# A four-layer gated cross-attention program: the late part's clearing, low weight parts, normalisation and sigmoid rearranged over the engines, and three products of the identity ahead of each turning

## The chip, the cores and the metric

The program runs on all eight cores of one Trainium2 chip. Each core has five engines that follow instruction lists of their own and meet through semaphores: PE (TensorE), DVE (VectorE), ACT (ScalarE), POOL (GpSimd) and SP (SyncE, which issues transfers). The metric is the device time of one execution in microseconds (us), that of the slowest core.

## The reference, cut to what matters

`x` holds 64 sequences of 128 rows and 128 features, the context 77 rows for each sequence. Eight steps add to `x`, each on a layer norm of it:

```python
x = x + tanh(g_xattn[l]) * attention_l(layernorm(x), ctx, ...)      # l = 0..3
x = x + tanh(g_ffn[l])   * ffn_l(layernorm(x), ...)
```

The change lies in what follows layer 1's attention:

```python
# ffn1: quantised; both amax are maxima over all of x and of hidden
hidden = gelu(quantize_a16(x) @ W_in_sim + b_in)
out = quantize_a16(hidden) @ W_out_sim + b_out
# attention 2: 16 heads of 8 features
attn = softmax(q @ k.T / sqrt(8) + (1 - mask) * -1e9)
out = (attn * group_prob[:, None]) @ v @ wo + bo
# ffn2: 8 experts of 128 hidden features
inh = sigmoid(x @ Wr / temperature)
dist = abs(inh - 1 / e)
w = exp(-dist / 0.1) * (inh >= lower) * (inh <= upper)   # where all are zero: two best of exp(-dist / 0.3)
out = sum_e w_e / sum(w) * ((silu(x @ Wg_e) * (x @ Wu_e)) @ Wd_e)
# attention 3: 16 heads, masked, no group_prob
# ffn3: 8 experts of 512 hidden features, the two best by x @ Wg + bg, softmax of the two
out = sum_e cw_e * (relu(x @ W1_e + b1_e) @ W2_e + b2_e)
```

## The kernel before, in words

**Tiling.** A group is T = 4 sequences, 128x512 elements with features or rows on the partitions. Since ffn1's quantisation needs maxima over all sequences, every core computes layers 0 and 1 for all 16 groups, up to ffn1's own part. From there on a core works on its own two groups alone, A and B: this late part, some 415 us of the 2001, is written by the class `Late` (L2502–2985), with one function for each engine (`pe`, `act`, `pool`, `dve`). The order of the instructions on each engine is the order of the calls there, written out by hand; engines wait for one another by counts of semaphores only.

**An attention of the late part** (`Attention`, L694–937) goes in halves: one half is eight of the 16 heads of one sequence, so a group has eight halves. `first_half` runs over A's, `second_half` over B's; both name the step `i` = 0 to 7. Turnings are counted 0 to 15 in attention 2 and 16 to 31 in attention 3. For each half PE forms the scores of the half two ahead (`pe_scores`, L785, L788), DVE subtracts the maximum (`dve_softmax`, L914, L920), ACT takes the exponential (L840), DVE sums and inverts (`dve_sums`, L925, L928), POOL multiplies by the group's probabilities in attention 2 (`pool_weight_probs`, L876) and by the inverse (`pool_normalise`, L885), and PE turns the eight heads (`pe_turn`, L800), which ACT copies (L847). After every second half `pe_attend` (L812) multiplies by the values. The values lie in `a.va`, two buffers of 77x2048 with zeros outside each head's own columns. They are cleared by two memsets of POOL (L2810, L2811) as soon as ffn1's scale of x is known (`scale_x`).

**ffn1's end** (`QuantFfn`, L2058–2300). ACT copies the turned x (L2202, L2205), DVE quantises in two steps a group (L2246, L2249), PE multiplies (L2156), ACT applies gelu (L2197); then the hidden values are quantised and PE multiplies by `W_out` (L2170). DVE adds the result to x for A and then B (`residual`, L2274), marks the stage as done, and only then takes A's statistics for attention 2.

**Products in three parts.** Products of ffn2 and ffn3 (L1066–1068, L2389–2391) take a high and a low part of each operand. The high part is a rounded copy, the low part the difference. For ffn2's weights ACT makes the high parts (`act_high`, L1410) at i = 5 of attention 2's first half and POOL the two low parts (`pool_low`, L1419, L1420) at i = 6. For ffn3's weights, in four pieces of 128x1024, ACT makes the high ones (L2408) at i = 0 to 3 and POOL the low ones (`pool_low`, L2432) at i = 4 to 7 of attention 3's second half. For x's parts DVE casts (L1267, L2474) and subtracts (L1269, L2476).

**ffn2.** Eight chunks c = 0 to 7 for A and then for B. PE forms gate and up (`pe_up`) and two chunks later the down product (`pe_down`, L1088); POOL multiplies the hidden values by the routing weights (`pool_weigh`, L1399). The routing goes PE logits (L1055), ACT sigmoid and two exponentials (`act_score`, L1128–1131), DVE distance, zone, fallback and weights (L1221–1260), PE (L1061). B's layer norm and routing are placed between A's chunks.

## Time and profile before

| | |
|---|---|
| median of three runs | 2001.86 us (1999.88 to 2002.89) |
| the profiled execution | 2002.71 us |
| its span, core 2 (slowest) | 2000.9 us |
| spans of the eight cores | 1982.9 to 2000.9 us |
| mean granted clock | 0.959 to 0.968 |
| busy shares on core 2: PE, DVE, ACT, POOL | 93%, 65%, 56%, 32% |

Rows come from one execution and, where nothing else is said, from core 2. The granted clock is a share of TensorE's 2.4 GHz; its levels are 1.0 and 0.5 (1.2 GHz), and a number between is a mean. In brackets stands how long an engine had been idle and what ended that. Turnings 0, 8, 15, 16, 24 and 31 begin on core 2 at 1685.9, 1719.1, 1747.2, 1816.5, 1852.3 and 1880.3 us.

### The profile page before, as it was taken

How to read it: one execution, taken by the hardware profiler on the slowest of the kernel's cores; microseconds unless marked ns; L12 is line 12 of the kernel's file. 1: busy time of each engine (PE TensorE's matmuls, PEld its weight loads, DVE VectorE, ACT ScalarE, POOL GpSimd, SP SyncE). 2: the span in 40 equal slices, each digit the busy share in tenths (PEclk: the TensorE clock that was granted, in tenths of full speed). 3: DMA queues.
4: the chain of work that ended last, by engine and by line, in shares of the span. 5: the costliest groups of instructions: out<-in, count | busy, mean ns of one | idle time of the engine just before them, and what ended most of it. 6: DMA issues, size and time to landing. Idle time of an engine off the chain costs nothing. (4 is left out here: it accounts for less than half of the span.)

```text
span 2000.9 us, 48155 instructions; the slowest of 8 cores (1982.9 to 2000.9 us)
## 1 busy us (share of the span) xinstructions
PE 1855.3 (93%) x19574; PEld 1434.4 (72%) x19574; DVE 1305.4 (65%) x3579; ACT 1111.2 (56%) x1661; POOL 644.7 (32%) x656
## 2 busy tenths in 40 slices
PE   5999999969999999799999999999999697878899
PEld 2666666657888888577777777777777444566698
DVE  2677777656666664666776777777776587755553
ACT  2555555534444443477777777777777393533421
POOL 3122222104445544422333333333332204744400
PEclk9999999979999999899999999999999897887899
DMA  7000000006554453000000000000000000031000
GB/s 208 9 9 9 12 9 9 3 31 123 107 106 87 87 104 68 10 8 5 5 5 5 5 5 5 5 5 5 5 2 1 22 21 5 1 127 43 1 6 6
DMA packets 33027, 64.56 MB, mean 32 GB/s; under 512 B 5465, under 2 KB 10184, under 8 KB 32296
## 3 DMA queue, kind: packets, MB, share of 16 engines
q1 hardware_dynamic: 31712, 61.11, 12.9%
q8 instruction: 157, 2.57, 0.6%
q14 instruction: 62, 0.51, 0.1%
q10 hardware_dynamic: 1096, 0.37, 0.1%
HBM read 60.39 MB, written 1.08 MB: 31 GB/s over the span
## 5 line engine op out<-in xcount | busy, mean ns | idle before, releaser
L1835 POOL TENSOR_TENSOR sb_arena<-sb_arena 128x1024 f32<-128x1024 f32 x64 | 122.1, 1908 | 440.7 <-DVE sb_arena L1919 440.7
L1171 POOL TENSOR_TENSOR sb_arena<-sb_arena 128x512 f32<-128x512 f32 x128 | 165.4, 1302 | 172.2 <-DVE sb_arena L1281 119.5
L1907 DVE TENSOR_REDUCE sb_arena<-sb_arena 77x16 f32<-77x1024 f32 (+1 forms) x128 | 154.2, 1205 | 70.0 <-ACT sb_arena L1696 49.7
L1281 DVE TENSOR_TENSOR sb_arena<-sb_arena,psum 128x512 f32<-128x512 f32 x144 | 97.5, 685 | 139.7 <-PE psum L1068 91.3
L1530 PE MATMUL psum<-sb_rounded 128*77 128x512 f32 (+1 forms) x384 | 182.8, 476 | 3.9 <-DVE sb_rounded L1900 3.9
L540 ACT ACTIVATE sb_arena<-psum 77x1024 f32<-77x1024 f32 x128 | 131.0, 1024 | 94.4 <-PE psum L427 94.4
L1144 ACT ACTIVATE sb_arena<-psum 128x512 f32<-128x512 f32 x144 | 86.1, 598 | 165.0 <-PE psum L1068 161.9
L1088 PEld LDWEIGHTS psum<-sb_f_down,sb_arena 128*128 128x128 f32 x1152 | 149.4, 191 | 15.9 <-POOL sb_arena L1171 5.2
L235 POOL TENSOR_TENSOR sb_ln_ve<-sb_ln_mom,sb_eps 128x4 f32<-128x4 f32 x72 | 20.5, 285 | 426.9 <-DVE sb_ln_mom L229 426.9
L1088 PE MATMUL psum<-sb_f_down,sb_arena 128*128 128x128 f32 x1152 | 152.1, 275 | 1.7 <-POOL sb_arena L1171 1.6
L1532 PE MATMUL psum<-sb_rounded 128*77 128x512 f32 (+1 forms) x384 | 152.3, 397 | 0.0
L1531 PE MATMUL psum<-sb_rounded 128*77 128x512 f32 (+1 forms) x384 | 152.3, 396 | 0.0
L1066 PE MATMUL psum<-sb_rounded 128*128 128x512 f32 x320 | 141.1, 441 | 0.0
L1578 PEld LDWEIGHTS psum<-sb_arena 128*128 128x128 f32 x1024 | 121.4, 191 | 14.2 <-issue 10.5
L1578 PE MATMUL psum<-sb_arena 128*128 128x128 f32 x1024 | 126.7, 277 | 1.2 <-ACT sb_arena L1718 1.2
L1068 PE MATMUL psum<-sb_rounded 128*128 128x512 f32 x320 | 127.9, 400 | 0.0
L1067 PE MATMUL psum<-sb_rounded 128*128 128x512 f32 x320 | 126.9, 397 | 0.0
L625 DVE TENSOR_REDUCE sb_arena<-psum 128x8 f32<-128x616 f32 x128 | 101.4, 792 | 35.6 <-PE psum L407 35.6
L407 PE MATMUL psum<-sb_arena 32*128 32x308 f32 x512 | 104.2, 482 | 5.6 <-DVE sb_arena L625 5.6
L243 DVE TENSOR_SCALAR sb_arena<-sb_x,sb_ln_mom,sb_ln_rstd 128x128 f32<-128x128 f32 x228 | 87.7, 447 | 14.9 <-POOL sb_ln_rstd L237 14.9
L1927 DVE TENSOR_TENSOR sb_arena<-psum,sb_arena 77x1024 f32<-77x1024 f32 x64 | 78.1, 1221 | 24.6 <-PE psum L1532 19.6
L1530 PEld LDWEIGHTS psum<-sb_rounded 128*77 128x77 f32 (+1 forms) x384 | 61.8, 161 | 41.1 <-issue 19.7
(315 smaller groups left out, 4473.7 us busy)
## 6 DMA issues: line engine op xcount, KB each, us to landing
sb_arena<-f_spread SPq DMA_DIRECT2D x32, 1024.0 KB
sb_arena<-in_ctx_T_dram SPq DMA_DIRECT2D x16, 154.0 KB, 2.2
sb_arena<-in_ctx_tok_dram SPq DMA_DIRECT2D x16, 154.0 KB
sb_x<-in_x_dram SPq DMA_DIRECT2D x2, 1216.0 KB, 19.2
sb_x_wide<-f_spread SPq DMA_DIRECT2D x4, 512.0 KB, 5.9
sb_arena<-f_spread SPq DMA_DIRECT2D x4, 512.0 KB, 7.6
sb_x_wide<-in_f_w_dram SPq DMA_DIRECT2D x1, 2048.0 KB, 12.9
sb_x<-in_f_w_dram SPq DMA_DIRECT2D x4, 512.0 KB, 5.6
```

What stands on the lines that cost most here:

```text
L540: act.activation(a.pT[m % 2][:, 2 * hf:2 * hf + 2, :], k.psum[0:S, a.ST[2 * hf]:a.ST[2 * hf] + 2, :], ACT.Exp).then_inc(s["exp"], 1)
L1066: pe.matmul(out, high, f.xh[g.u], start=True, stop=False)
L1067: pe.matmul(out, high, f.xl[g.u], start=False, stop=False)
L1068: return pe.matmul(out, low, f.xh[g.u], start=False, stop=True)
L1088: last = pe.matmul(k.bank(f.Y)[:, t * P:(t + 1) * P], f.h[c % f.ring][:, t * P:(t + 1) * P], w.down[:, c, :], start=(c == 0 and t == 0), s ...
L1171: pool.tensor_tensor(f.h[c % f.ring], f.prod[c % 2], f.spread[g.u][:, c, :], ALU.mult).then_inc(s["h"], 1)
L1530: pe.matmul(bank, high[:, own], w_high[:, cols], start=True, stop=False)
L1531: pe.matmul(bank, high[:, own], w_low[:, cols], start=False, stop=False)
L1532: last = pe.matmul(bank, low[:, own], w_high[:, cols], start=False, stop=True)
L1578: last = pe.matmul(k.bank(f.O)[:, b * P:(b + 1) * P], f.qts[:, p, :], f.ms[:, p, :], start=(p == 0), stop=(p == f.pairs - 1))
L1835: pool.tensor_tensor(q, q, f.inv[1].unsqueeze(2).broadcast_to([P, HEADS, f.hd]), ALU.mult).then_inc(s["qn"], 1)
L1907: dve.tensor_reduce(f.ss[j][0:n], f.sq[j][0:n].rearrange("p (h d) -> p h d", h=HEADS), AX, ALU.add).then_inc(s["ss" + e], 1)
```

## The change

1. *Clearing.* `a.va` is cleared by ACT (`act_zeros`: two copies of a column times zero), after the copies of the turned x and ahead of ffn1's first gelu, and no longer by POOL. The buffers of the attention are laid out anew, so that this can happen while ffn1 still runs.
2. *ffn1's end.* A's statistics stand between the two residuals; PE, ACT, POOL and DVE no longer wait for the stage's mark.
3. *Low parts of weights.* ffn2's: high parts ahead of attention 2, low parts on DVE at i = 4 and 6 of its first half. ffn3's: high parts at i = 6, 7 of attention 3's first half and 0, 1 of the second; low parts on POOL at i = 0, 2 and on DVE at i = 1, 3 of the second half.
4. *Sigmoid* as 1 / (1 + exp(−x / temperature)): one exponential on ACT, an addition and a reciprocal on DVE.
5. *Group B in ffn2*: its steps come one chunk later on PE, ACT and DVE, and on POOL `ln_rstd` of B stands behind the second weighing of A.
6. *Products.* `pe_turn` issues IDLE = 3 products of the identity with itself (128x128 by 128x128, fp32) ahead of each turning. They write columns that the turning overwrites.

```diff
@@ Attention @@
+    IDLE = 3
...
     def pe_turn(a, pe, w, g, i):
         src = a.pg[i % 2] if w.fside else a.sm[i % 4]
+        wait(pe, s["pT"], 2 * n - 1)
+        for _ in range(a.IDLE):
+            pe.matmul(k.bank(a.PT[0])[:, 0:P], k.ident[:], k.ident[:], start=True, stop=True)
         pe.wait_ge(s["norm"], n + 1)
...
+    def act_zeros(a, act):
+        for u in range(2):
+            last = act.activation(a.va[u].rearrange("s t h c -> s (t h c)"),
+                                  a.k.ident[0:S, 0:1].broadcast_to([S, T * HEADS * ROWS]), ACT.Copy, scale=0.0)
+        last.then_inc(a.s["zeros"], 1)
@@ routing of ffn2, ACT and DVE @@
-            act.activation(f.inh[g.u], logits, ACT.Sigmoid, scale=w.inv_temp[:]).then_inc(s["score"], 1)
+            act.activation(f.inh[g.u], logits, ACT.Exp, scale=w.minus_inv_temp[:]).then_inc(s["score"], 1)
...
+        dve.tensor_scalar(f.cw[u], f.inh[u], 1.0, None, ALU.add).then_inc(s["dist"], 1)
+        dve.wait_ge(s["dist"], 4 * g.n + 1)
+        dve.reciprocal(f.inh[u], f.cw[u]).then_inc(s["dist"], 1)
+        dve.wait_ge(s["dist"], 4 * g.n + 2)
@@ low parts of ffn2's weights @@
-    def pool_low(f, pool):
-        pool.wait_ge(f.s["high_w"], 3)
-        pool.tensor_tensor(f.gate_l, f.gate, f.gate_h, ALU.subtract)
-        pool.tensor_tensor(f.up_l, f.up, f.up_h, ALU.subtract).then_inc(f.s["high_w"], 1)
+    def dve_low(f, dve, part):
+        dve.wait_ge(f.s["high_w"], 3)
+        low, whole, high = ((f.gate_l, f.gate, f.gate_h), (f.up_l, f.up, f.up_h))[part]
+        ins = dve.tensor_tensor(low, whole, high, ALU.subtract)
+        if part == 1:
+            ins.then_inc(f.s["high_w"], 1)
@@ QuantFfn, ACT and DVE @@
         k.weights_in(act, f.stage)
+        f.late.attention.act_zeros(act)
         act.wait_ge(s["scale_x"], 5)
...
-        for g in k.own():
-            residual(g)
+        residual(k.own()[0])
+        dve.wait_ge(s["added"], 1)
+        k.ln_stats(dve, k.own()[0], k.ln_first("attn2"))
+        residual(k.own()[1])
         dve.wait_ge(s["added"], k.OWN)
-        dve.sem_inc(k.s_stage, 1)
@@ Late.pe, ffn2 @@
-            if c == 2:
+            if c == 3:
                 pe.wait_ge(s["yt"], w2.G0 + 2)
                 f.pe_prepare(pe, B, 0)
-            elif c == 3:
+            elif c == 4:
                 f.pe_prepare(pe, B, 1)
-            elif c == 7:
-                f.pe_prepare(pe, B, 2)
...
+            if c == 0:
+                f.pe_prepare(pe, B, 2)
@@ Late.act @@
-                elif i == 5 and w is w2:
-                    f.act_high(act)
+                elif i >= 6 and w is w3:
+                    e.act_high(act, i - 6)
...
-                if i < e.PIECES and w is w3:
-                    e.act_high(act, i)
+                if i < 2 and w is w3:
+                    e.act_high(act, i + 2)
...
         k.weights_in(act, w2.stage)
+        f.act_high(act)
@@ Late.pool @@
-                if i == 6 and w is w2:
-                    f.pool_low(pool)
...
-                if i >= 4 and w is w3:
-                    e.pool_low(pool, i - 4)
-        pool.wait_ge(l.quant.s["scale_x"], 5)
-        pool.memset(a.va[0], 0.0)
-        pool.memset(a.va[1], 0.0).then_inc(a.s["zeros"], 1)
+                if i in (0, 2) and w is w3:
+                    e.low(pool, i)
...
-        k.ln_rstd(pool, B, k.ln_first(f.w.stage) + 1)
         for c in range(8):
             f.pool_weigh(pool, A, c)
+            if c == 1:
+                k.ln_rstd(pool, B, k.ln_first(f.w.stage) + 1)
@@ Late.dve @@
+                elif i in (4, 6) and w is w2:
+                    f.dve_low(dve, i // 2 - 2)
...
+                if i in (1, 3) and w is w3:
+                    e.low(dve, i)
...
-        apply(B, f.w.stage)
         for c in range(2, 8):
             f.dve_hidden(dve, A, c)
-            if c == 3:
+            if c == 2:
+                apply(B, f.w.stage)
+            elif c == 4:
                 f.dve_parts(dve, B)
                 f.dve_route_distance(dve, B)
```

Three places of the order show what moves. The first is PE at attention 2's first turning. Before: the scores of a half (L785, L788), the turning (L800) and the next scores.

```order
L788 MATMUL psum<-sb_arena,sb_ident_b 128x308 x2
L800 MATMUL psum<-sb_ident,sb_arena 77x128 [waits at_pT,at_norm]
L800 MATMUL psum<-sb_ident,sb_arena 77x128 x3
L800 MATMUL psum<-sb_ident,sb_arena 77x128 [waits at_pT]
L800 MATMUL psum<-sb_ident,sb_arena 77x128 x3
L785 MATMUL psum<-sb_arena 128x308 [waits at_sub]
```

With the change (scores are L787 and L790, the turning L805, the products L800):

```order
L790 MATMUL psum<-sb_arena,sb_ident_b 128x308 x2
L800 MATMUL psum<-sb_ident 128x128 [waits at_pT]
L800 MATMUL psum<-sb_ident 128x128 x2
L805 MATMUL psum<-sb_ident,sb_arena 77x128 [waits at_pT,at_norm]
L805 MATMUL psum<-sb_ident,sb_arena 77x128 x3
L805 MATMUL psum<-sb_ident,sb_arena 77x128 [waits at_pT]
L805 MATMUL psum<-sb_ident,sb_arena 77x128 x3
L787 MATMUL psum<-sb_arena 128x308 [waits at_sub]
```

Three products stand ahead of the turning, behind a wait for a bank that is free and ahead of the wait for POOL's normalisation.

The second is POOL at the end of attention 2's first half. Before, with the weighing of half 8 (L876, third row), the two low parts, and the normalisation of half 8 (L885):

```order
L876 TENSOR_TENSOR sb_arena<-sb_arena,sb_x 128x616 [waits at_turned,at_exp]
L885 TENSOR_TENSOR sb_arena<-sb_arena 128x616 [waits at_rden,at_pg]
L876 TENSOR_TENSOR sb_arena<-sb_arena,sb_x 128x616 [waits at_turned,at_exp]
L1419 TENSOR_TENSOR sb_rounded<-sb_x_wide,sb_rounded 128x1024 [waits f02_high_w]
L1420 TENSOR_TENSOR sb_rounded<-sb_x_wide,sb_rounded 128x1024
L885 TENSOR_TENSOR sb_arena<-sb_arena 128x616 [waits at_rden,at_pg]
L876 TENSOR_TENSOR sb_arena<-sb_arena,sb_x 128x616 [waits at_turned,at_exp]
L885 TENSOR_TENSOR sb_arena<-sb_arena 128x616 [waits at_rden,at_pg]
```

With the change (weighing L888, normalisation L897):

```order
L888 TENSOR_TENSOR sb_arena<-sb_arena,sb_x 128x616 [waits at_turned,at_exp]
L897 TENSOR_TENSOR sb_arena<-sb_arena 128x616 [waits at_rden,at_pg]
L888 TENSOR_TENSOR sb_arena<-sb_arena,sb_x 128x616 [waits at_turned,at_exp]
L897 TENSOR_TENSOR sb_arena<-sb_arena 128x616 [waits at_rden,at_pg]
L888 TENSOR_TENSOR sb_arena<-sb_arena,sb_x 128x616 [waits at_turned,at_exp]
L897 TENSOR_TENSOR sb_arena<-sb_arena 128x616 [waits at_rden,at_pg]
```

The two parts are gone from between a weighing and a normalisation.

The third is POOL at the end of attention 3. Before, from the norm's reciprocal root (L237) on, with the normalisations (L885) and the four low parts (L2432):

```order
L237 TENSOR_TENSOR sb_ln_rstd<-sb_ln_ve,sb_minus_half 128x4 [waits ln_var_eps]
L885 TENSOR_TENSOR sb_arena<-sb_arena 128x616 [waits at_rden] x2
L2432 TENSOR_TENSOR sb_rounded<-sb_x,sb_rounded 128x1024 [waits f3_w1_h]
L885 TENSOR_TENSOR sb_arena<-sb_arena 128x616 [waits at_rden]
L2432 TENSOR_TENSOR sb_rounded<-sb_x,sb_rounded 128x1024 [waits f3_w1_h]
L885 TENSOR_TENSOR sb_arena<-sb_arena 128x616 [waits at_rden]
L2432 TENSOR_TENSOR sb_rounded<-sb_x,sb_rounded 128x1024 [waits f3_w1_h] x2
```

With the change (normalisations L897, low parts L2456):

```order
L897 TENSOR_TENSOR sb_arena<-sb_arena 128x616 [waits at_rden] x4
L2456 TENSOR_TENSOR sb_rounded<-sb_x,sb_rounded 128x1024 [waits f3_w1_h]
L897 TENSOR_TENSOR sb_arena<-sb_arena 128x616 [waits at_rden]
L880 TENSOR_TENSOR sb_x<-sb_x,sb_arena 128x512 [waits at_yt]
L897 TENSOR_TENSOR sb_arena<-sb_arena 128x616 [waits at_rden]
L235 TENSOR_TENSOR sb_ln_ve<-sb_ln_mom,sb_eps 128x4 [waits ln_moments]
L237 TENSOR_TENSOR sb_ln_rstd<-sb_ln_ve,sb_minus_half 128x4 [waits ln_var_eps]
L2456 TENSOR_TENSOR sb_rounded<-sb_x,sb_rounded 128x1024 [waits f3_w1_h]
L897 TENSOR_TENSOR sb_arena<-sb_arena 128x616 [waits at_rden] x4
```

Two low parts are left on POOL, both ahead of the last four normalisations.

## Rows read from the trace of the kernel before

**Rows 1.** Spans and granted clock of the cores: the slowest core.

```profile
core 2: 2000.9 us, clock 0.959
```

**Rows 2.** Windows, core 2: length, busy PE, PEld, DVE, ACT, POOL, clock, DMA, GB/s.

```profile
1685.90:1719.10 33.20, 25.41 (x225) 16.95 (x225) 21.88 (x38) 17.72 (x29) 27.84 (x23) 0.86 0.01 1
1719.10:1748.10 29.00, 25.96 (x243) 19.50 (x243) 21.75 (x50) 16.17 (x28) 20.57 (x17) 0.76 0.01 2
1748.10:1816.50 68.40, 53.27 (x321) 43.41 (x319) 38.95 (x122) 23.01 (x35) 28.75 (x28) 0.89 0.33 108
1816.50:1852.30 35.80, 34.07 (x225) 22.67 (x226) 21.90 (x47) 15.37 (x27) 14.33 (x15) 0.64 0.08 31
1852.30:1885.00 32.70, 22.82 (x244) 16.87 (x242) 24.39 (x64) 18.12 (x30) 20.17 (x14) 0.87 0.01 2
```

**Rows 3.** Windows, core 6: its turnings 16 to 24.

```profile
1806.20:1834.70 28.50, 25.60 (x224) 17.08 (x225) 21.46 (x47) 15.21 (x26) 14.29 (x15) 0.88 0.10 36
```

**Rows 4.** Timeline, core 2, around the clearing: start, us, engine, line, operation, [idle before].

```profile
1592.55 2.11 DVE L2246 TENSOR_SCALAR sb_arena<-sb_x,sb_arena 128x512 f32<-128x512 f32 x1
...
1592.57 1.80 POOL L2810 MEMSET sb_arena<- 77x2048 f32 x1 [0.49 <-DVE sb_arena L2283]
...
1596.60 0.47 DVE L2246 TENSOR_SCALAR sb_arena<-sb_x,sb_arena 128x512 f32<-128x512 f32 x1
...
1596.82 6.46 PE L2156 MATMUL psum<-sb_x,sb_arena 128*128 128x512 f32 x11 [5.35 <-DVE sb_x L2249]
...
1598.99 0.78 ACT L2197 ACTIVATE sb_arena<-psum,sb_f_bin,sb_arena 128x512 f32<-128x512 f32 x1 [7.68 <-PE psum L2156]
```

**Rows 5.** Groups of instructions: an ACT copy of 2048 columns (mean ns).

```profile
L1749 ACT ACTIVATE sb_arena<-sb_arena 128x2048 f32<-128x2048 f32 x15 | 28.8, 1917 | 0.2
```

**Rows 6.** Timeline, core 2: the two residuals.

```profile
1667.42 1.40 DVE L2274 SCALAR_TENSOR_TENSOR sb_x<-psum,sb_arena,sb_x 128x512 f32<-128x512 f32 x2
```

**Rows 7.** Timeline, core 2: POOL's low part and turning 8.

```profile
1713.21 2.35 POOL L1419 TENSOR_TENSOR sb_rounded<-sb_x_wide,sb_rounded 128x1024 fp32r<-128x1024 f32 x1
...
1719.08 1.99 PE L800 MATMUL psum<-sb_ident,sb_arena 128*77 128x128 f32 x8 [5.75 <-POOL sb_arena L885]
```

**Rows 8.** One line's instructions: DVE's part of 128x1152 (ns).

```profile
L1308 DVE TENSOR_TENSOR sb_rounded<-sb_arena,sb_rounded x1: 1357/1357/1357, 445.5 to 445.5; 128x1152 fp32r<-128x1152 f32 x1
```

**Rows 9.** Timeline, core 2: casts with and without POOL beside them, last layer's start.

```profile
1767.26 0.42 DVE L1267 CAST sb_rounded<-sb_arena 128x512 fp32r<-128x512 f32 x1
...
1872.89 2.54 DVE L2474 CAST sb_rounded<-sb_arena 128x512 fp32r<-128x512 f32 x1
...
1880.31 1.99 PE L800 MATMUL psum<-sb_ident,sb_arena 128*77 128x128 f32 x8 [3.71 <-POOL sb_arena L885]
...
1884.96 0.76 PE L2389 MATMUL psum<-sb_rounded 128*128 128x512 f32 x1 [2.66 <-issue]
```

**Rows 10.** Timeline, core 2: ACT's load of the sigmoid's table and its use.

```profile
1742.86 1.28 ACT L1128 ACT_TABLE_LOAD   x1
...
1744.15 0.29 ACT L1128 ACTIVATE sb_arena<-psum,sb_f_inv_temp 128x32 f32<-128x32 f32 x1
```

**Rows 11.** Timeline, core 2: group B's normalisation and A's first down product.

```profile
1758.40 0.20 POOL L235 TENSOR_TENSOR sb_ln_ve<-sb_ln_mom,sb_eps 128x4 f32<-128x4 f32 x1 [1.40 <-DVE sb_ln_mom L229]
...
1758.68 1.03 POOL L237 TENSOR_TENSOR sb_ln_rstd<-sb_ln_ve,sb_minus_half 128x4 f32<-128x4 f32 x1
...
1761.09 2.04 PE L1088 MATMUL psum<-sb_f_down,sb_x 128*128 128x128 f32 x8 [4.77 <-POOL sb_x L1399]
```

**Rows 12.** Chain of waits, core 2, last layer: four down products at either level.

```profile
1891.30 1.71 PE psum L2400 x8
...
1893.94 0.89 PE psum L2400 x8
```

**Rows 13.** Waits of PE, core 2, 1656 to 1890: us in total, times, longest.

```profile
PE psum L800 <- POOL sb_arena L885: 20.3, 10, 5.7
```

**Rows 14.** Windows, core 2: a stretch without a gap on PE.

```profile
1835.40:1849.00 13.60, 13.60 (x96) 8.72 (x98) 6.46 (x11) 6.07 (x10) 3.37 (x4) 0.50 0.00 0
```

55 lines of the change are left out of this document (27 added, 28 removed).

## The prediction

> **What bounds the kernel now.** I read the clocks and spans of the cores first, then busy times by stage, then for each edit the timeline around the operation it moves. Only the last fifth of the program is touched, from the start of layer 1's feed-forward on the own groups to the end, some 415 us of core 2, which is the slowest core, so that every microsecond on its path is one of the metric [rows 1]. The table by stage [rows 2] shows that PE is busy in most of each attention half and yet not all of it (25.4 of 33.2 us, then 26.0 of 29.0, then 34.1 of 35.8). Its clock is granted in part: 0.86, 0.76 and 0.64. The stage of 35.8 us is the telling one. Core 6 does the same eight turnings in 28.5 us at 0.88 [rows 3]. The 7.3 us between them is what the low level of the clock (1.2 of 2.4 GHz) costs there. So two kinds of gain are open: waits at single places where PE stands still for another engine, and clock. The waits can be read off; the clock can't.
>
> **Clearing of the values' buffers.** Two memsets of POOL run just as DVE quantises. DVE's first step takes 2.11 us beside them and the same step four lines later 0.47 [rows 4]. PE's first product of the stage has been idle for 5.35 us and waits for DVE's steps. There are two such steps beside the two memsets, so 2 x 1.64 = 3.3 us; I take −3.2. On ACT the clearing costs two copies of 77x2048. The form 128x2048 takes 1.92 [rows 5], so 3.8 us. ACT stood idle for 7.68 us before its gelu at 1598.99 [rows 4], that is from 1591.3. With the stage 3.2 earlier the gelu is due at 1595.8, and the copies end at 1595.1: covered, with 0.6 to spare. Without that cover it costs up to 3.8. Bounds −3.3 to +0.5.
>
> **The end of layer 1's feed-forward.** Both residuals take 1.40 us as a pair [rows 6] ahead of A's statistics; now one of them stands behind them: −0.7 at most, and −0.6 taken. Removing the stage's begin waits frees engines that have nothing ready: 0.
>
> **Low parts of the gated layer's weights.** POOL's first of two takes 2.35 us and starts at 1713.21, with the second right behind it; only then comes the normalisation, and PE's turning at 1719.08 has been idle for 5.75 us [rows 7]. POOL is rid of 2 x 2.35 = 4.7, of which I count 4.6 for PE, since POOL's next operand (DVE's reciprocal) was ready before. DVE gets two parts of 128x1024. Its 128x1152 takes 1.36 [rows 8], so 1.2 each when alone. A two-input operation beside a busy POOL can be stretched: the cast at 1872.89, which runs beside a low part of POOL, takes 2.54, and a cast of the same form at 1767.26 0.42, so 2.1 more [rows 9]. Each part then costs 1.2 to 3.3. DVE is busy for 21.9 of 33.2 us in this stage [rows 2], so part of both lies beside PE's and ACT's steps. I take +1.5 for the two (bounds 0 and 6.6), nearest to the row of DVE alone, because POOL is now lighter. Net −3.1. The high parts on ACT move ahead of the attention, where ACT waits for PE: 0.
>
> The Trainium skill (SBUF — State Buffer, Who interferes with whom) says that a VectorE instruction with both inputs in SBUF contends with a GpSimd instruction that reads SBUF, and that the one that comes later is blocked for the whole of the other. By that rule each of the four parts on DVE would be late by up to one POOL instruction, or make one late, and the saving of this edit and of the next but two would shrink. The rows agree that the lock exists (the cast above); whether it falls on these places they don't show, and it is one of the rivals.
>
> **Sigmoid as an exponential.** ACT loads the sigmoid's table for 1.28 us at 1742.86 and applies it at 1744.15, right behind [rows 10]; then the exponential's table comes back. The routing waits for the first of these loads only; the second ran beside DVE's work in part. Two small DVE operations (0.2 each) are added: −1.3 + 0.4 = −0.9. For B the loads lie beside products: 0. Bounds −2.2 (both loads on the path) and +0.4.
>
> The Trainium skill (ScalarE: Activation LUTs, What ACT_TABLE_LOAD costs) puts a switch of tables at about 2.66 us, a drain of about 1.38 included. The row shows the next activation directly behind the 1.28 us load, so the row decides here; by the page the term would be −2.3.
>
> **Order of group B in the gated layer.** PE waited 4.77 us at 1761.09 for POOL's first weighing of A [rows 11], which stood behind the two steps of B's reciprocal root: 1.40 us of waiting for the moments, 0.20 and 1.03 us of work, 2.6 in all. Moving these behind the second weighing frees at most that. In exchange B's routing starts and ends one chunk later. I take −1.0. Bounds −2.6, and the same amount on the other side, +2.6, when B's combination arrives late.
>
> **Low parts of the last layer's weights.** The last turning waits 3.71 us for POOL, behind it the first product of the layer waits another 2.66 [rows 9], both for the row of four low parts on POOL at the end of the second half. They are now spread over i = 0 to 3, two on POOL and two on DVE. The 2.66 goes; of the 3.71 the stretch of the cast goes, 2.1. DVE's two parts cost as above, +1.5. Net −3.3; bounds −6.3 and +1.9 (both parts stretched fully).
>
> **Three products ahead of each turning.** 32 turnings, 96 products. Four products of that kind take 0.89 us at the full level and 1.71 at the low one [rows 12], so three cost 0.67 or 1.28, and all of them 21.4 or 41 us. Ahead of ten turnings PE is idle, 20.3 us in all [rows 13]; of these waits each can swallow one set, some 5.4 us after the edits above have taken the longest. Two sets more fall into waits of PE elsewhere. In the rest, where PE was idle for less than 0.67 between steps, a set costs part of itself, because the chain ACT–DVE–POOL and not PE alone paces the halves (PE idle 7.8 of 33.2, 3.0 of 29.0, 1.7 of 35.8, 9.9 of 32.7 us in rows 2). I take +12 (bounds 5 and 21.4).
>
> Against that stands the clock. What the products do is keep PE busy where it stood still. In this trace the level falls after waits: the stage that begins with the 5.75 us wait runs at 0.76, and the last layer begins at the low level after waits of 3.71 and 2.66 (four products 1.71, two microseconds later 0.89, rows 12). If it stays up, core 2's stage of 35.8 falls towards core 6's 28.5, −7.3; the stage of 29.0 at 0.76 gives −3.9 (the low level holds in 2 x (1−0.76) = 0.48 of it, 14 us, and I take a little over half of those, 7.8 us, as PE's work that others wait for, halved); the last layer's first 8.5 us, nearly all PE's, give −3.8. Sum −15 (bounds 0, if the level stays as it is, and −22, below). Net −3 for the products.
>
> **Sum.** −3.2 −0.6 −3.1 −0.9 −1.0 −3.3 = −12.1, and with the products −15. The profiled execution took 2002.7 us, 0.8 above the median of 2001.9; from it 1987.7, and against the median **1987**.
>
> **Rivals.** Least settled is the clock. In favour of its staying low: for 13.6 us of the third attention half PE had no idle at all and the clock was 0.50 throughout [rows 14]. Products that fill gaps can't raise what was low without gaps.
> (a) *The level stays full nearly everywhere, the gated layer's 68.4 us at 0.89 among it.* Its low share, 0.22 of 68.4 us = 15 us, then gives half of PE's work back, about 7, and the products hide better by 2: 1987 − 9 = 1978.
> (b) *DVE becomes the bound.* The four parts are stretched to 3.3 us each, 13.2 rather than 3.0, of whose 10.2 more I let 2 hide, and move each half's softmax with them: 1987 + 8 = 1995.
> (c) *Slower: the products lie on PE's path and buy no clock.* Place: the turnings of both attentions, where PE is the busiest engine (34.1 of 35.8). Price: 16 to 21.4 us at the full level. Against it stand the 12.1 of the other edits: 2002.7 − 12.1 + 16 to 21.4 = 2007 to 2012. It decides from the point where the uncovered products cost 12.1 us more than the clock returns; with the products at +12 and no clock gain the kernel would stay where it is, 2003.
> That the products don't reach the chip, or don't act, gives 1990, the sum of the other edits; it lies in the forecast's range.
>
> **Chances.** Forecast 0.58; (a) 0.12; (b) 0.15; (c) 0.15. The measurement can tell about 0.2%, 4 us. Forecast and (a) are faster, of (b) two thirds (0.10), since nothing hidden and a later chain put it at 2000; of (c) 0.11 is slower and 0.04 the same. That makes faster 0.80, same 0.09, slower 0.11. The range of 8 in 10 is 1976 to 2000: down to (a) with its bounds, up through (b), with most of (c) left out.
>
> **What would show it.** Right: the first quantisation steps at 0.5 us and PE's wait of 5.35 near 2; no wait over 2 us ahead of turning 8 and turning 31; one sigmoid table load gone; core 2's third attention half at 31 us or less with a clock above 0.85 (28.5 plus the uncovered sets), and the last layer's first down products at 0.89. Wrong: that stage again at 0.64 and longer than 36 us (c); low parts on DVE of over 2.5 us with PE waiting for the normalisation behind them (b); a wait of ACT's gelu for the clearing; B's combination arriving after the products that need it. The prediction as a whole fails if the four attention halves together (130.7 us now) take longer than 130.

## The result and the profile after

The changed kernel takes **1992.2 us** (median of five, 1991.7 in its profiled execution) where the kernel before took 2001.9: a ratio of 0.9951 with a 95% interval of 0.9934 to 0.9967, 9.7 us less. Executions in which the cores of one die ran at a lower clock than those of the other, two of these five, count in no ratio. Forecast were 1987 and a range of 1976 to 2000: faster, as forecast, by two thirds of the 14.9 us. What follows shows that the sum came near with several of its terms wrong.

The cores' spans and clocks in the profiled execution of the change:

```profile
core 2: 1979.7 us, clock 0.972
core 3: 1989.9 us, clock 0.969
```

Core 2 was the slowest before with 2000.9 us [rows 1]; now core 3 is, with 1989.9, and the clock is 0.969 to 0.972 everywhere. The windows of core 3, by the same stages as in [rows 2] (turnings 0 to 8, 8 to 15 and the first product of the gated layer, to turning 16, to 24, to the last layer's first product), with the last layer as a sixth row:

```profile
1680.70:1712.20 31.50, 30.42 (x273) 22.85 (x274) 21.69 (x36) 15.14 (x27) 23.42 (x20) 0.90 0.01 1
1712.20:1741.60 29.40, 25.02 (x287) 19.69 (x285) 25.74 (x56) 13.68 (x27) 20.72 (x17) 1.00 0.01 2
1741.60:1813.90 72.30, 55.94 (x328) 45.91 (x325) 38.82 (x124) 21.71 (x34) 28.62 (x28) 0.85 0.27 100
1813.90:1845.30 31.40, 30.36 (x272) 22.79 (x273) 21.60 (x47) 16.37 (x28) 14.28 (x15) 0.90 0.12 42
1845.30:1877.60 32.30, 28.77 (x287) 22.96 (x285) 26.56 (x66) 16.24 (x28) 15.55 (x12) 0.84 0.01 2
1877.60:1989.90 112.30, 108.54 (x783) 99.01 (x780) 49.54 (x136) 25.22 (x39) 2.48 (x3) 1.00 0.02 6
```

Compared with core 2's rows of before, the first three clocks are 0.90, 1.00 and 0.85 for 0.86, 0.76 and 0.89; the stage that was 35.8 us at 0.64 is 31.4 at 0.90. The gated layer's stage has become longer, 72.3 us for 68.4, and at a lower clock.

One core says little about such stages, since each has its own stretches of low clock. So here is a table over all cores: from the start of the turnings and of the last layer's first product on each of the eight cores, the length of each stage, and the mean of the eight, in us. "Late part" is its sum, from ffn1's first product to the last instruction. The other kernels of the table are the experiments below.

```
                         ffn1   to t0  t0-8  t8-15 t15-16 t16-24 t24-31 t31-f3 ffn3   late part
before                   62.1   27.7   33.3  29.4  68.3   30.1   28.3   4.7    115.3  399.1
the change               61.8   27.5   31.5  28.5  71.4   30.9   30.6   1.1    112.5  395.8
idle0                    61.8   27.5   29.0  29.8  72.3   29.8   30.8   0.8    113.8  395.8
prod_only                61.9   27.6   35.7  30.8  68.2   31.1   27.6   4.7    115.6  403.1
gated_old                62.0   27.5   31.6  28.5  68.5   30.8   30.2   1.3    112.6  393.1
f2_pool                  62.2   27.5   35.8  31.2  71.3   31.4   30.7   1.1    112.5  403.8
f3_pool                  61.7   27.5   31.5  28.5  71.5   31.3   27.6   4.7    115.6  399.9
low_at4                  62.0   27.4   31.6  28.5  70.9   31.0   27.4   0.9    112.4  392.2
old_order_at4_again      62.4   27.5   31.7  28.5  68.9   30.9   27.4   0.9    112.3  390.5
not_first                62.6   27.5   29.2  28.7  68.5   30.8   27.4   1.1    112.4  388.3
zeros_pool               62.2   27.5   31.6  28.5  71.7   30.9   30.7   1.1    112.5  396.8
sigmoid_old              62.5   27.2   31.9  28.6  71.7   31.0   31.0   1.1    112.4  397.4
second_halves            65.2   27.3   30.7  28.7  69.6   32.3   27.7   1.2    112.5  395.2
```

The columns t0-8, t8-15, t16-24 and t24-31 are the first to the fourth half. "t15-16" is the gated layer's stage, "t31-f3" goes from turning 31 to the last layer's first product (L2413, before L2389), "ffn3" from there to the end. In `second_halves` two cores of one die took 73 to 74 us in ffn1, so that its sums stand for little.

The late part is 3.3 us shorter in the mean; the clearing, which lies ahead of it, gives 3.2 more; what is left of the 9.7 fits with the slowest core no longer being one that was caught at the low level (35.8 us in the third half where the mean of the eight was 30.1). In these two executions the mean of the eight spans fell by 7.5 us, from 1990.3 to 1982.8, and the slowest core was 10.6 us over that mean before and 7.1 after.

**Clearing.** The timeline of core 3, by the same columns as [rows 4]:

```profile
1588.62 3.70 ACT L832 ACTIVATE sb_arena<-sb_ident 77x2048 f32<-77x2048 f32 x2
...
1590.42 0.48 DVE L2269 TENSOR_SCALAR sb_arena<-sb_x,sb_arena 128x512 f32<-128x512 f32 x1
1590.94 0.43 DVE L2272 TENSOR_SCALAR sb_x<-sb_arena 128x512 f32<-128x512 f32 x1
...
1591.52 8.79 PE L2178 MATMUL psum<-sb_x,sb_arena 128*128 128x512 f32 x16 [2.17 <-DVE sb_x L2272]
...
1593.66 0.78 ACT L2219 ACTIVATE sb_arena<-psum,sb_f_bin,sb_arena 128x512 f32<-128x512 f32 x1 [1.34 <-PE psum L2178]
```

ACT's two copies take 3.70 us together, DVE's step 0.48 rather than 2.11, and PE's wait is 2.17 rather than 5.35 [rows 4]. ACT's copies end at 1592.3 and the gelu starts at 1593.66: covered.

**Low parts of the gated layer.** DVE's two parts and turning 8, core 3:

```profile
1699.71 1.27 DVE L1439 TENSOR_TENSOR sb_rounded<-sb_x_wide,sb_rounded 128x1024 fp32r<-128x1024 f32 x1
...
1708.19 1.28 DVE L1439 TENSOR_TENSOR sb_rounded<-sb_x_wide,sb_rounded 128x1024 fp32r<-128x1024 f32 x1
...
1712.18 1.04 PE L805 MATMUL psum<-sb_ident,sb_arena 128*77 128x128 f32 x8
```

1.27 and 1.28 us: neither is stretched. Turning 8 has no wait in brackets; before it had one of 5.75 [rows 7]. Both edits are in this: without the products (`idle0`) the wait is 1.47 us, with the products and POOL's parts at their old places (`prod_only`) 4.05.

**The end of attention 3.** POOL's and DVE's low parts of the last layer's weights (L2456), the norm's application on DVE (L243) and the turnings (L805), core 3:

```profile
1858.34 2.37 POOL L2456 TENSOR_TENSOR sb_rounded<-sb_x,sb_rounded 128x1024 fp32r<-128x1024 f32 x1
...
1859.39 3.09 DVE L243 TENSOR_SCALAR sb_arena<-sb_x,sb_ln_mom,sb_ln_rstd 128x128 f32<-128x128 f32 x4
...
1861.93 1.99 PE L805 MATMUL psum<-sb_ident,sb_arena 128*77 128x128 f32 x8 [2.27 <-POOL sb_arena L897]
1862.40 1.21 DVE L2456 TENSOR_TENSOR sb_rounded<-sb_x,sb_rounded 128x1024 fp32r<-128x1024 f32 x1
...
1876.72 1.10 PE L805 MATMUL psum<-sb_ident,sb_arena 128*77 128x128 f32 x8 [0.76 <-POOL sb_arena L897]
...
1877.57 0.48 PE L2413 MATMUL psum<-sb_rounded 128*128 128x512 f32 x1
```

The last turning waits 0.76 rather than 3.71 and the last layer's first product, 1877.57, doesn't wait, where it did for 2.66 [rows 9]. But a new wait of 2.27 us stands ahead of the turning at 1861.93, and this turning takes 1.99 us rather than 1.04: the clock has fallen. The row above names the reason: POOL's low part starts at 1858.34, and DVE's four norm instructions beside it take 3.09 us. On five cores this half takes 30.2 to 31.6 us; on the other three (0, 4 and 7) it takes 29.4, and the low level comes only at turning 31, which takes 1.99 us there. The wait at the end has two causes again: it is 2.4 to 3.4 us on seven cores without the products (`idle0`), and 1.68 with the products and the low parts at their old places (`prod_only`). The wait of 2.66 is gone without the products too, so that it is the low parts' alone. The chain of waits of the last layer has four down products at 0.89 from the first that it shows, and none at 1.71 [rows 12]:

```profile
1881.27 0.89 PE psum L2424 x8
```

### The profile page after: what moved, and what is told of

It is laid out like the page before. It is cut to its first block, busy times and chain, and to the rows that moved or that the text cites. A ratio compares the mean times of both kernels' runs of the same rounds, so it can differ in the third digit from the quotient of the medians.

```text
span 1989.9 us, 48540 instructions; the slowest of 8 cores (1976.7 to 1989.9 us)
## 1 busy us (share of the span) xinstructions
PE 1861.5 (94%) x19766; PEld 1447.7 (73%) x19766; DVE 1307.6 (66%) x3588; ACT 1110.2 (56%) x1660; POOL 631.0 (32%) x650
## 4 chain that ended last, share of the span: by engine, by line
PE 65%; DVE 6%; issue 3%; ACT 2%; POOL 2%; DMA 1%; DVEq 0%; SPq 0%; POOLq 0%; ACTq 0%
PE psum L1100 7%; PE psum L1599 6%; PE psum L1551 5%; PE psum L1553 4%; PE psum L1552 4%; PE psum L1078 3%; PE psum L1080 3%; PE psum L1565 3%; PE psum L1079 3%; PE psum L1580 3%; PE psum L1625 3%; PE psum L2424 3%; PE psum L1589 3%; PE psum L2178 3%; PE psum L1632 3%
## 5 line engine op out<-in xcount | busy, mean ns | idle before, releaser
L243 DVE TENSOR_SCALAR sb_arena<-sb_x,sb_ln_mom,sb_ln_rstd 128x128 f32<-128x128 f32 x228 | 88.7, 450 | 14.5 <-POOL sb_ln_rstd L237 14.5
L1551 PEld LDWEIGHTS psum<-sb_rounded 128*77 128x77 f32 (+1 forms) x384 | 61.5, 160 | 41.0 <-issue 19.5
```

Of the source, the lines that this page charges most:

```text
L1551: pe.matmul(bank, high[:, own], w_high[:, cols], start=True, stop=False)
```

## The experiments

All are told against the change or the kernel before, by the ratio of the times to that of the kernel before on the same chip; the change's own is 0.9951. 0.001 is 2 us.

**1. Without the products** (`idle0`).

```diff
-    IDLE = 3
+    IDLE = 0
```

> The change without the three products ahead of each turning (IDLE = 0), all else kept. Theory 1, the prediction's: the products cost 12 us and give back 15 in clock, so that without them the kernel takes 3 us more than the change, some 1995, with the third attention half (turnings 16 to 24) at 28.5 to 35.8 us depending on the core and the last layer's first down products at 1.71 us on every core. Theory 2, from the trace of the change: the level of the clock in the halves was lifted only in attention 2, and the products cost more in attention 3 (the fourth half went from 28.3 to 30.6 us) than they give; without them the fourth half is back at 28.3, the third at 28 to 30, the last layer starts at the low level and loses 2.5 us; in all within 2 us of the change. Theory 3: the products give nothing, and without them the kernel is faster than the change by 5 us or more.

Measured: ratio 0.9962 (0.9938 to 0.9987), 2.2 us over the change, less than the intervals can tell apart. The table tells more: turnings 0 to 8 take 29.0 us without the products and 31.5 with them, the next half 29.8 and 28.5, the gated stage 72.3 and 71.4, the third half 29.8 and 30.9, the fourth 30.8 and 30.6, the last layer 113.8 and 112.5. With 0.3 between turning 31 and the last layer, the products cost 3.9 us and give back 3.7. (The gated stage alone spreads over 70 to 77 us between this kernel's cores, so that its 0.9 is soft. Each figure is the net of a stage, in which cost and gain can stand together.)

What they do change is the spread. Windows of core 0, the slowest of this kernel, for the first, second and third half:

```profile
1686.50:1715.50 29.00, 25.61 (x225) 16.91 (x225) 21.45 (x36) 15.46 (x27) 23.52 (x20) 0.89 0.01 1
1715.50:1745.50 30.00, 27.16 (x235) 19.41 (x235) 24.65 (x50) 14.14 (x26) 20.56 (x17) 0.69 0.01 2
...
1817.50:1853.10 35.60, 33.89 (x224) 22.58 (x225) 21.80 (x47) 16.25 (x27) 14.24 (x15) 0.64 0.08 31
```

and of core 1 for the third:

```profile
1810.60:1839.00 28.40, 25.43 (x225) 17.03 (x225) 21.44 (x47) 16.15 (x27) 14.30 (x15) 0.89 0.10 38
```

Same work, 35.6 us at 0.64 against 28.4 at 0.89, and PE is busy for 33.9 of the 35.6. With the products every core takes 28.7 to 31.7 us in this half. So at the same clock of 0.89 to 0.90 the products cost a core 3 us there (28.4 to 31.4) and save one that was caught at the low level 4.

This doesn't hang on one execution: in all eleven kernels here that have the products ahead of these turnings, no core of 88 takes more than 31.7 us, and in the three that don't (before, `idle0`, `second_halves`) nine of 24 take 32.3 to 36.4. The spans of the cores in all executions that count say the same: the mean of the eight is 1983.7 us with the products and without (medians of 3 and 12 executions), and from the fastest core to the slowest it is 13.2 us with them and 19.5 without.

By the time alone, theories 1 and 2 can't be told apart; by the mean of the cores it is theory 2, except that the third half did not stay within 28 to 30 on every core, and that the fourth did not go back to 28.3: its 30.6 are not the products'.

**2. The products alone** (`prod_only`): the kernel before with the three products and their wait.

```diff
+        wait(pe, s["pT"], 2 * n - 1)
+        for _ in range(3):
+            pe.matmul(k.bank(a.PT[0])[:, 0:P], k.ident[:], k.ident[:], start=True, stop=True)
         pe.wait_ge(s["norm"], n + 1)
```

> The kernel before with the three products ahead of each turning and nothing else. Theory 1 (clock returns more than the products cost): 3 us under before, 1999. Theory 2 (gains at the places where PE waited, costs elsewhere, about even): within 2 us of before, the first two attention halves of equal length or shorter with no stretch at the low level, the fourth 2 us longer, the last layer's product part 2.5 us shorter. Theory 3 (cost only, 16 to 21 us): 2018 or more.

Measured: ratio 0.9998 (0.9971 to 1.0025). Here the late part grows by 4.0 us in the mean (33.3 to 35.7, 29.4 to 30.8, 30.1 to 31.1; only the fourth half falls, 28.3 to 27.6), and the slowest core hides it, since none has 35.8 any more. Over all executions that count the mean of the eight spans is 3.4 us longer than before (1994.6 for 1991.2), and the distance from the fastest core to the slowest 10.6 us rather than 18.0. Where POOL's low parts still make PE wait for 4.05 us ahead of turning 8, three products ahead of that wait don't keep the full level: the half behind it is 30.8 us at 0.87, where the change has 28.5 at 1.00. The last layer isn't shorter either, 115.6, against the 2.5 expected. Theory 2 by the time, but not by its places.

**3. Group B's steps of the gated layer at their old places** (`gated_old`); on PE, for one:

```diff
-            if c == 3:
+            if c == 2:
                 pe.wait_ge(s["yt"], w2.G0 + 2)
                 f.pe_prepare(pe, B, 0)
...
-            if c == 0:
-                f.pe_prepare(pe, B, 2)
```

> The change with group B's steps in the gated layer at their old places on PE, ACT, DVE and POOL. Theory 1, the prediction's (the new order gains 1.0): 1 us more than the change, the stretch from turning 15 to turning 16 at 72 us in the mean of the cores. Theory 2, from the trace of the change, where this stretch went from 68.3 to 71.4: the new order costs 3 us, so that this kernel is 3 us under the change, about 1989, and the stretch is 68 us. Theory 3: the stretch is longer for another reason (the exponential in place of the sigmoid, or the transfers of the routing weights falling elsewhere), and it stays at 71.

Measured: ratio 0.9939 (0.9916 to 0.9963), 2.4 us under the change, and the stage at 68.5 rather than 71.4. The intervals overlap; the stage doesn't leave it open, since all kernels of the table with the new order have 70.9 to 72.3 us there, and those with the old one 68.2 to 68.9 (`second_halves`, with its two disturbed cores, 69.6). Theory 2. The waits of POOL in this stage point to the reason (us in total, times, longest). Core 3 of the change:

```profile
POOL sb_x L1418 <- DMA sb_arena<-f_spread: 10.0, 1, 10.0
```

and core 3 with the old order:

```profile
POOL sb_x L1418 <- DMA sb_arena<-f_spread: 7.1, 1, 7.1
...
POOL sb_ln_ve L235 <- DVE sb_ln_mom L229: 1.4, 1, 1.4
```

POOL's first weighing of B waits for the transfer that spreads B's routing weights over the partitions. On the eight cores this wait is 8.1 to 10.1 us in the change (mean 9.0), 5.0 to 7.2 with the old order and 4.8 to 7.0 in the kernel before (both 5.9). The new order starts the transfer later. SyncE issues it on core 3 of the change, where turning 15 began at 1740.72, at

```profile
1779.08 0.28 SPq L1027 DMA_DIRECT2D f_spread<-sb_arena  x1
```

and on core 3 with the old order, where turning 15 began at 1743.26, at

```profile
1779.57 0.28 SPq L1027 DMA_DIRECT2D f_spread<-sb_arena  x1
```

That is 38.4 us behind the turning for 36.3, so 2.1 of the 2.9 by which the wait has grown; the rest is mostly that POOL is free 1.0 us earlier. What the new order was made for comes to less than it looked. It removes the 1.4 us of waiting for the moments in the last row above, but POOL's first weighing of A then waits 1.75 us for the transfer of A's own weights, and PE's wait for it is 3.87 us on core 3 of the change, 4.76 with the old order. The edit moves all of B's steps back at once, on four engines, so that the 2.9 us are the whole order's; that the transfer is their cause is read from the waits, and no run changed it alone.

**4. POOL clears again** (`zeros_pool`).

```diff
-        f.late.attention.act_zeros(act)
...
+        pool.wait_ge(l.quant.s["scale_x"], 5)
+        pool.memset(a.va[0], 0.0)
+        pool.memset(a.va[1], 0.0).then_inc(a.s["zeros"], 1)
```

> The change with the clearing by POOL's two memsets again, behind the scale of x, and without ACT's two copies. Theory 1 (the memsets block DVE's two quantising steps): 3.2 us more than the change, the first two steps of DVE at 2.1 and 2.0 us each and PE's wait for them at 5.3. Theory 2 (the earlier start of the products in the change has another cause, such as where the cores happen to arrive): no difference beyond 1 us.

Measured: ratio 0.9966 (0.9937 to 0.9995), 3.0 us over the change. The timeline repeats the rows of before to 0.01 us:

```profile
1588.49 2.11 DVE L2268 TENSOR_SCALAR sb_arena<-sb_x,sb_arena 128x512 f32<-128x512 f32 x1
1588.52 1.80 POOL L2829 MEMSET sb_arena<- 77x2048 f32 x1 [0.49 <-DVE sb_arena L2305]
...
1590.63 1.99 DVE L2271 TENSOR_SCALAR sb_x<-sb_arena 128x512 f32<-128x512 f32 x1
...
1592.77 19.74 PE L2178 MATMUL psum<-sb_x,sb_arena 128*128 128x512 f32 x41 [5.35 <-DVE sb_x L2271]
```

2.11 and 1.99 us for DVE, 5.35 for PE. Theory 1, and the size is right. The interval alone wouldn't tell it; the rows do, and so does the mean of the eight spans, 1987.0 us for 1983.7.

**5. The last layer's low parts on POOL at steps 4 to 7** (`f3_pool`).

```diff
-                if i in (0, 2) and w is w3:
-                    e.low(pool, i)
+                if i >= 4 and w is w3:
+                    e.low(pool, i - 4)
...
-                if i in (1, 3) and w is w3:
-                    e.low(dve, i)
```

> The change with the last layer's four low parts on POOL at steps 4 to 7 of the second half again (the high parts on ACT stay at their new places). Theory A (the new places take the waits of 3.7 and 2.7 us at the end away, but the low part at step 2 holds the port while DVE applies the norm, 3.09 us for four instructions of 0.3, and PE waits 2.3 us for POOL behind it and falls to the low level): turnings 24 to 31 some 27.6 us as in the kernel before with the products, rather than 30.6, and from turning 31 to the last layer's first product 4.7 rather than 1.1; in all 0 to 1 us over the change. Theory B (the fourth half is longer for the products alone): it stays at 30.6 and the whole is 3.6 over the change.

Measured: ratio 0.9965 (0.9925 to 1.0005), too wide for the time. By the stages it is as theory A says: the fourth half 27.6, from turning 31 to the last layer 4.7, and the last layer 115.6 rather than 112.5, since it starts at the low level again; the late part 4.1 us over the change. Its sum, 0 to 1 us, left the last layer's 3.1 out, and theory B's 3.6 is nearer. PE's wait ahead of the last layer's first product (L2413) is back, as in [rows 9]:

```profile
PE psum L2413 <- issue: 2.7, 1, 2.7
```

**6. POOL's second low part at step 4 rather than 2** (`low_at4`).

```diff
-                if i in (0, 2) and w is w3:
-                    e.low(pool, i)
+                if i in (0, 4) and w is w3:
+                    e.low(pool, i // 2)
```

> The change with POOL's second low part of the last layer's weights at step 4 rather than 2 of the second half, past the norm's application on DVE; nothing else. Theory A: DVE's four norm instructions take 1.1 us rather than 3.1, PE's wait of 2.3 and the 10 us at the low level behind it go, turnings 24 to 31 take 28 us rather than 30.6, the last layer's start stays at 1.1, and the kernel is 2.5 us under the change. Theory B (the fourth half is longer for the products): no difference.

Measured: ratio 0.9937 (0.9893 to 0.9981), 2.8 under the change, not clear of its interval, and 3.2 by the stage: the fourth half 27.4 us rather than 30.6, on every core. The timeline of the slowest core for the same operations as above:

```profile
1860.60 1.11 DVE L243 TENSOR_SCALAR sb_arena<-sb_x,sb_ln_mom,sb_ln_rstd 128x128 f32<-128x128 f32 x4
...
1860.82 1.10 PE L805 MATMUL psum<-sb_ident,sb_arena 128*77 128x128 f32 x8
...
1865.03 2.38 POOL L2456 TENSOR_TENSOR sb_rounded<-sb_x,sb_rounded 128x1024 fp32r<-128x1024 f32 x1
...
1868.65 1.10 PE L805 MATMUL psum<-sb_ident,sb_arena 128*77 128x128 f32 x8 [0.18 <-POOL sb_arena L897]
...
1873.94 1.10 PE L805 MATMUL psum<-sb_ident,sb_arena 128*77 128x128 f32 x8 [1.68 <-POOL sb_arena L897]
...
1874.79 0.48 PE L2413 MATMUL psum<-sb_rounded 128*128 128x512 f32 x1
```

The norm takes 1.11, and the turning beside it doesn't wait; the next normalisation stands right behind POOL's part, and the turning that needs it waits only 0.18. The last turning waits 1.68 us rather than 0.76, and takes 1.10 even so. Nothing was changed but the place, and POOL's part as such takes 2.38 us at either. The Trainium skill (SBUF — State Buffer, Who interferes with whom) counts tensor_scalar among the VectorE operations that can take the pair of ports shared with GpSimd, the one blocking the other for a whole instruction. The trace agrees: 3.09 us beside POOL's part, 1.11 without it.

**7. Both repairs** (`old_order_at4`, and once more as `old_order_at4_again`): the edits of 3 and 6 together.

> Both repairs together: group B's steps of the gated layer at their old places, and POOL's second low part at step 4. If both stand for what they were read as, 3 from the first and 2.5 from the second: 5.5 us under the change, about 1986.5, a ratio to the kernel before of 0.992; if they overlap (the clock's level in the last half was given by the waits before it), 3 to 4 us.

> The kernel with both repairs once more, beside the last one on the same chip, since the chip of its first measurement was disturbed (an interval of 0.984 to 0.996). From the stages of its undisturbed cores, 3 us from group B's old order and 3.2 from the low part's place: 6 us under the change, a ratio of 0.992.

Measured: first 0.9897 (0.9839 to 0.9955), an interval too wide to use; the second time 0.9915 (0.9891 to 0.9938), 1986.0 us in the median of five, 6.2 under the change, where 6 were expected. Late part 390.5 against 395.8, so that 5.3 of the 6.3 that the two gave one by one (2.7 and 3.6) are there.

**8. Products ahead of the second halves alone** (`second_halves`), on top of both repairs.

```diff
-        for _ in range(a.IDLE):
+        for _ in range(a.IDLE if g.n == 1 else 0):
```

> The kernel with both repairs, with the products ahead of the turnings of the second halves alone (16 of 32). Theory P (the products cost 2.5 us in attention 2's first half and 1.1 in attention 3's and give 1.3 in the second halves each): 3.6 us less in the sum of the cores, turnings 0 to 8 at 29.0 and not 31.5. Against it: without them some cores fall to the low level for the whole of turnings 16 to 24 (35.7 us rather than 31.4), and since the slowest core counts, the gain is 0 to 2 us or a loss of 2.

Measured: ratio 0.9918 (0.9879 to 0.9957). The times behind it lie in two groups, five at 1982.4 to 1984.4 us and four at 1995.8 to 2000.5, so that the ratio describes neither; the profiled execution is of the second. Some cores fall to the low level in attention 3's first half, here core 2, whose window of turnings 16 to 24 is:

```profile
1807.90:1844.20 36.30, 34.59 (x230) 23.23 (x231) 21.81 (x47) 16.89 (x29) 14.23 (x15) 0.65 0.08 30
```

Three of the eight cores took 35.7 to 36.4 us there, two 32.3 and 32.4, three 26.9 to 29.7. Only the halves are read in this execution. The products of attention 3's first half take this spread away. In the mean of the cores they aren't shown to be worth having: 32.3 us here without them, but 29.8 in `idle0` and 30.1 before, and 30.6 to 31.4 with them. Attention 2's first half takes 29.0 to 29.5 us on four cores without products. On the other four it takes 31.9 to 32.5 at 0.71 to 0.72, and two of these four (0 and 1) weren't among the cores that ffn1 held up: without products a core can fall there as well.

**9. Low parts of the gated layer on POOL again** (`f2_pool`).

```diff
-                elif i in (4, 6) and w is w2:
-                    f.dve_low(dve, i // 2 - 2)
...
+                if i == 6 and w is w2:
+                    f.dve_low(pool, 0)
+                    f.dve_low(pool, 1)
```

> The change with the two low parts of the gated layer's weights on POOL again, after the weighing of step 6 in attention 2's first half. As read in the trace of the change, the parts on DVE take 1.27 us each and no step of POOL is stretched: the edit is worth the 4.6 us of POOL's wait less what the two parts put on the path. Expected with POOL's parts: turnings 0 to 8 some 34.5 us where the change has 31.5 (the kernel before with products alone has 35.7), the wait ahead of turning 8 back at over 4 us, the next half 1 to 2 us longer for the low level behind it; 3 to 5 us over the change. If the parts on DVE cost as much as they save (rival b), no difference.

Measured: ratio 0.9993 (0.9974 to 1.0012), 8.4 us over the change where 3 to 5 were expected: of all parts the one that matters. The stages: turnings 0 to 8 35.8 rather than 31.5, turnings 8 to 15 31.2 rather than 28.5. Core 1, its slowest:

```profile
1712.97 4.65 POOL L1439 TENSOR_TENSOR sb_rounded<-sb_x_wide,sb_rounded 128x1024 fp32r<-128x1024 f32 x2
...
1718.84 1.99 PE L805 MATMUL psum<-sb_ident,sb_arena 128*77 128x128 f32 x8 [3.98 <-POOL sb_arena L897]
```

The wait ahead of turning 8 is 3.98 us, and the turning runs at the low level, 1.99. A part of the 8.4 is that level, 2.7 us in the half behind the wait.

**10. The sigmoid's own table** (`sigmoid_old`).

```diff
-            act.activation(f.inh[g.u], logits, ACT.Exp, scale=w.minus_inv_temp[:]).then_inc(s["score"], 1)
+            act.activation(f.inh[g.u], logits, ACT.Sigmoid, scale=w.inv_temp[:]).then_inc(s["score"], 1)
```

> The change with the sigmoid's own table and activation again in the gated layer's routing. Prediction: 0.9 us over the change, all of it between turnings 12 and 15 of attention 2 or in the routing weights' arrival. From the traces so far the stretch from turning 15 to 16 is alike with and without it (68.2 against 68.3 us with the old order): then it lies beside other work and the difference is 0 there, and shows at turnings 13 to 15 if anywhere.

Measured: ratio 0.9951 (0.9933 to 0.9969), no difference. ACT's rows, core 6:

```profile
1735.01 1.28 ACT L1140 ACT_TABLE_LOAD   x1
1736.31 0.29 ACT L1140 ACTIVATE sb_arena<-psum,sb_f_inv_temp 128x32 f32<-128x32 f32 x1
1736.61 1.28 ACT L1142 ACT_TABLE_LOAD   x1
```

Both loads are back, 1.28 us each with the activation right behind, and nothing is later for them: turnings 8 to 15 take 28.6 us with them and 28.5 without, turnings 15 to 16 71.7 and 71.4. It isn't that nothing waits for the routing. PE does, in the change too, and the row that shows why the saved load brings nothing is DVE's. Core 3 of the change:

```profile
1735.95 1.55 POOL L888 TENSOR_TENSOR sb_arena<-sb_arena,sb_x 128x616 f32<-128x616 f32 x1 [0.70 <-ACT sb_arena L852]
...
1736.17 1.37 DVE L1233 TENSOR_SCALAR sb_arena<-sb_arena 128x32 f32<-128x32 f32 x1
...
1745.53 0.60 PE L1073 MATMUL psum<-sb_ident,sb_arena 128*8 128x128 f32 x4 [1.30 <-DVE sb_arena L1276]
```

and core 6 with the sigmoid's own table, where the first such step is the subtraction that follows:

```profile
1736.63 0.18 DVE L1233 TENSOR_SCALAR sb_arena<-sb_arena 128x32 f32<-128x32 f32 x1 [1.25 <-ACT sb_arena L1140]
```

The added addition takes 1.37 us beside POOL's weighing and ends with it, where a step of the same form takes 0.18 alone. With the added reciprocal, 0.35, that is more than the load of 1.28 which they replace. On all eight cores DVE's last step of the routing starts 4.6 us behind turning 15, before and after the change alike. With the sigmoid's own table it starts 3.7 us behind it on four cores and 4.4 on the other four, and the time is no shorter, so that an earlier routing isn't shown to be worth anything here.

The Trainium skill (ScalarE: Activation LUTs, What ACT_TABLE_LOAD costs) puts a switch at some 2.66 us; these rows show 1.28 and the next activation 0.01 to 0.02 us behind it, and of neither anything in the time.

**11. Products everywhere but in attention 2's first half** (`not_first`), on top of both repairs.

```diff
-        for _ in range(a.IDLE):
+        for _ in range(0 if w.fside and g.n == 0 else a.IDLE):
```

> Both repairs, and the products ahead of all turnings except those of attention 2's first half (24 of 32). The products cost 2.5 us there (29.0 without them, 31.5 with them), and the cores that fell to the low level did so in attention 3's first half. Expected: turnings 0 to 8 at 29.0 us, turnings 16 to 24 at 30 to 31.4 on every core, and 2 us under the kernel with both repairs. If the products of the first half also keep the clock of the second (28.5 for 29.8 without them), 1 us.

Measured: **1984.2 us** in the median of five, ratio 0.9906 (0.9884 to 0.9929), the lowest median of all, 1.8 us under the kernel with both repairs by the medians, 2.2 by the late part (388.3 and 390.5); their intervals overlap, the first half doesn't (28.9 to 29.5 us and 31.3 to 32.0 over the cores). Windows of core 5, its slowest, for the first, third and fourth half:

```profile
1683.20:1712.60 29.40, 26.69 (x231) 17.91 (x231) 21.67 (x36) 15.39 (x27) 23.58 (x20) 0.88 0.01 1
...
1811.40:1841.60 30.20, 29.12 (x273) 22.16 (x274) 21.67 (x47) 16.30 (x28) 14.31 (x15) 0.94 0.11 41
1841.60:1869.90 28.30, 24.94 (x287) 19.70 (x285) 24.36 (x66) 15.78 (x28) 15.52 (x12) 1.00 0.01 2
```

29.4, 30.2 and 28.3 us, at 0.88, 0.94 and 1.00.

## Why the prediction was right, and which of its steps were wrong

*The sign and the size of the whole.* Faster was forecast by 14.9 and measured by 9.7. The named terms were −12.1 for the rearrangement and −3 for the products. The kernel without the products measures the first directly: ratio 0.9962, −7.6 us; the products on top of it bring the other 2.2, which isn't clear of the intervals. So most of what is missing is missing from the rearrangement, and the forecast came as near as it did because errors of both signs cancelled in it. One by one, in the same order, and with the products present except where said:

- *Clearing*, −3.2 forecast: 3.18 us by PE's wait (5.35 to 2.17), 3.0 by the ratio. Right, and the cover on ACT was there with 1.3 us to spare.
- *ffn1's end*, −0.6: 0.2 by the stage before turning 0 (27.7 to 27.5). It wasn't tried alone.
- *Low parts of the gated layer*, −3.1: between 7.0 (stages) and 8.4 us (ratio). Mis-sized in both of its parts. The two DVE parts cost little, where +1.5 was taken: turnings 0 to 8 are 4.3 us shorter for 4.65 us of POOL's parts. They ran where POOL was all but idle. The second met the start of POOL's weighing, which took 1.62 us rather than 1.38; DVE's two took 1.27 and 1.28. The cast that the prediction argued from [rows 9] has one input and not two, so that this row didn't bear on them. And PE's wait of 5.75 [rows 7] had a price behind it, since the half that followed ran at the low level in part. That price, 2.7 us, was booked under the products.
- *Sigmoid*, −0.9: 0. The step failed at "two small DVE operations (0.2 each)": they took 1.37 and 0.35 us, the first because it stood beside POOL's weighing, and that is all of the load of 1.28 and more. The rival (b) named this mechanism, but for the four low parts.
- *Group B's order*, −1.0: +2.4 to +2.9. The sign is wrong. The bound of +2.6 had the mechanism (B's combination comes late), but the argument looked at the wait of 4.77, which the edit relieves by 0.9 us only, and not at the transfer of the routing weights that the moved steps issue, 5 to 7 us of wait on POOL in the trace of before.
- *Low parts of the last layer*, −3.3: −3.7 to −4.1 by the stages. The size is about right, the account isn't: the two waits and the late clock at the end were worth 6.7 us (3.6 between turning 31 and the last layer, 3.1 in the last layer), and 3.0 were lost again, at a place that the prediction didn't look at, to POOL's part beside DVE's norm. Of the wait of 3.71, from which the prediction took 2.1 for these low parts, the products alone take 2.0 (1.68 is left in `prod_only`).
- *Products*, +12 −15: +3.9 −3.7 in the mean of the cores; by the ratio 2.2 us of gain, not clear of the interval, where 3 net were forecast. The +3.9 is a net of stages and so too low for the cost: the two first halves alone are 2.5 and, at the same clock, 3.0 us longer with them. Even so of 21.4 us of products most is covered; that it would be less than half was the wrong guess. The two kinds of term don't add up independently either: the same products cost 4.0 us on the kernel before and 0 on the rearranged one, in the mean of the cores. On the side of the gain, much of what was booked as their clock belongs to the waits: the last layer is 1.5 of its 2.8 us shorter without any product (`idle0`), and with them the half behind turning 8 stays at 31.2 as long as POOL's wait stands ahead of it (`f2_pool`).

*The rivals.* (a), the full level nearly everywhere, no: the gated stage fell to 0.85. (b), DVE as the bound, no, though the stretch it rests on did come, for the norm's application beside POOL's part and for the routing's addition beside POOL's weighing, and not for DVE's parts. (c), the products on PE's path with no clock in return, is what the kernel before with the products alone does in the mean of its cores (+4.0 us), at a quarter of the price, and without being slower, as the slowest core gains. The row that spoke for (c), 13.6 us at 0.50 with PE busy throughout [rows 14], was read rightly: a core that has fallen can stay there with PE busy (33.9 of 35.6 us in `idle0`). With the products no core stayed there for so long in this half; by what they prevent it isn't shown.

*The signs named ahead.* The quantising steps at 0.5 us, the wait near 2 us, no wait over 2 us ahead of turnings 8 and 31 (none, and 0.76 to 1.68), the last layer's down products at 0.89: seen. The third half was named for core 2, at 31 us or less and over 0.85; core 2 takes 30.1 at 0.94, core 3 31.4 at 0.90. The wait ahead of turning 31 would have missed its sign without the products, and both waits are theirs in part, so that these two signs don't tell the edits apart. One sign of failure was seen, B's combination behind the products that need it. The four halves of the windows take 31.5 + 29.4 + 31.4 + 32.3 = 124.6 us, under the 130 named. That sign was weak: 130.7 was core 2's, caught at the low level, and in the mean of the eight cores the same stretch took 125.8 us before and 122.6 after.
